# Cross-attention with an expert layer on one core: tokens sorted by expert, norm and gate moved into attention, two heads per pass of the score matmuls

## The chip, the cores and the metric

The kernel runs on 1 core of one Trainium2 chip. The metric is the device time of one execution in microseconds (us), the median of several runs. A core has five engines with instruction streams of their own: TensorE (PE; PEld is its weight load), VectorE (DVE), ScalarE (ACT), GpSimd (POOL) and SyncE (SP), which here only issues DMAs. They wait for each other through semaphores.

## The reference

x and ctx are 8 batches of 512 tokens with 256 features. Sixteen heads of 16 features, eight experts of 256 x 256.

```python
q = layernorm(x) @ Wq.T + bq;  k = ctx @ Wk.T + bk;  v = ctx @ Wv.T + bv
z = softmax(q k^T per head, no scaling) v          # heads of 16
y = z + layernorm(x)
x1 = x + (layernorm(y) * gamma + beta)
xf = layernorm(x1)
e = argmax(xf @ gate_w.T)                          # one of 8, the first at a tie
out = x1 + xf + xf @ expert_w[e].T
```

In this kernel the heads' outputs for (group of 4 heads, 512 queries) are laid out as one tile of 128 tokens, so that attention group G yields the token tile G: 32 groups of four heads (`GALL`), 32 token tiles (`NT`).

## The kernel before, in words

Products that need float32 accuracy are split in parts. A float32 operand becomes a high part (fp32r) and a rest, and three matmuls (high x high, rest x high, high x rest) make the product; for attention scores the q and k operands are cut into three bf16 parts each, stacked on the rows: six blocks of 16 rows (96 rows, `ROWS`), and three rows more for the shift (99, `SROWS`), in one matmul.

**Phase 1, projections** (`phase1`, one batch at a time, a loop with two batches per turn): VectorE takes the statistics of x and normalises it (L765 to L782), TensorE projects k (L1133, L1138), v and q (L1073), ScalarE makes the high parts (L611) and the middle parts (L622), VectorE the rests (L793), GpSimd the low bf16 parts (L483) and the rest of ctx (L459). SP stores the parts to DRAM (`op_scr`, L336) and loads them back in the stacked layout (`load_op`, L360).

**Phase 2, attention** (`phase2`, for each group G of four heads): the row maxima come first and from scores of their own. `score` (L1106) makes two 128 x 512 score tiles per unit, VectorE reduces each unit of 1024 columns (L799), eight units a group, two groups ahead. The maxima are transposed (L805), cut in three bf16 parts (L628, L464 to L469), stored and fetched as three rows of `q_op` by SP (`store_shift`, `fetch_shift`), so that the second score matmul, `shifted` (L1199), yields scores minus their maximum with keys on the partitions. ScalarE takes the exponential (L710), `attend` (L1211) multiplies with the values: four heads side by side in column tiles of 32, accumulated over four key tiles in one bank; a column of ones gives the sum. The order on TensorE is written out by hand in `phase2`: for each head h, `st(h,0) mx(h,0,0) st(h,1) mx(h,0,1) st(h,2) attend(G-1, key tile h) mx(h,1,0) st(h,3) mx(h,1,1)`. Score tiles go in head order: exponentials of a group are kept whole, and the values are applied one group later. ScalarE copies the result out (L694), VectorE transposes it (L878) and inverts the sum (L881), GpSimd adds z (`add_z`, L521, L526).

**Phase 3, experts** (`phase3`, for each of 32 token tiles): VectorE normalises y (L919) and x1 (L919 again), GpSimd applies gamma, beta and the residual (L553, L555, L560), TensorE transposes xf (L1254), multiplies with the gate (L1269) and with **all eight experts** (`expert_pair`, L1261: 4 x 6 matmuls of 128 x 512), VectorE finds the best expert (`choose`, L976 to L987) and mixes (L1002, L1005), ScalarE and GpSimd take the last two experts (L738, L570). SP loads x and stores the result. All experts' weights are cut into high and rest by VectorE at the end of attention (L957, L969).

## Time and profile before

| | us |
|---|---|
| median of 3 runs (693.38 to 695.66) | 695.49 |
| span of the profiled execution, first to last instruction | 691.7 |
| phase 1, to the first row maxima of group 1 | 0 to about 102 |
| attention, to the last exponential | about 110 to 482.6 |
| experts, first to last | 488.8 to 691.7 |

The profiled execution's own time is not given apart from its span. The profile lists busy time by engine; the granted clock is 1.00 when TensorE runs at 2.4 GHz and 0.50 at 1.2 GHz. Matmuls are pipelined, so the mean duration of one (392 ns) is longer than the distance between two (0.22 us).

### The profile page before, as it was taken

How to read it: one execution, taken by the hardware profiler on the slowest of the kernel's cores; microseconds unless marked ns; L12 is line 12 of the kernel's file. 1: busy time of each engine (PE TensorE's matmuls, PEld its weight loads, DVE VectorE, ACT ScalarE, POOL GpSimd, SP SyncE). 2: the span in 40 equal slices, each digit the busy share in tenths (PEclk: the TensorE clock that was granted, in tenths of full speed). 3: DMA queues.
4: the chain of work that ended last, by engine and by line, in shares of the span. 5: the costliest groups of instructions: out<-in, count | busy, mean ns of one | idle time of the engine just before them, and what ended most of it. 6: DMA issues, size and time to landing. Idle time of an engine off the chain costs nothing.

```text
span 691.7 us, 13773 instructions
## 1 busy us (share of the span) xinstructions
PE 655.9 (95%) x3456; PEld 339.6 (49%) x3456; DVE 612.6 (89%) x1167; ACT 424.2 (61%) x860; POOL 318.5 (46%) x459
## 2 busy tenths in 40 slices
PE   5989879999999999999999999987999999999997
PEld 4877742323222222222222222221688888888886
DVE  5999979898989898989898899886899999989987
ACT  5867656777777777777777777788232323233231
POOL 6665644121212121221212121226698888888882
PEclk9999987999999999999999999999999999999999
DMA  8679865323132313132222223501011111111100
GB/s 249 222 249 293 258 184 143 94 51 94 51 95 50 93 50 93 50 85 57 80 63 74 69 64 79 170 3 26 19 44 45 45 45 43 33 45 45 45 31 24
DMA packets 62793, 61.48 MB, mean 89 GB/s; under 512 B 26416, under 2 KB 54320, under 8 KB 62512
## 3 DMA queue, kind: packets, MB, share of 16 engines
q1 hardware_dynamic: 62768, 61.19, 30.3%
q8 instruction: 11, 0.18, 0.1%
q14 instruction: 14, 0.11, 0.1%
HBM read 41.49 MB, written 19.66 MB: 88 GB/s over the span
## 4 chain that ended last, share of the span: by engine, by line
PE 81%; DVE 9%; issue 4%; ACT 2%; DMA 2%; POOL 1%; SPq 1%; DVEq 0%; POOLq 0%; ACTq 0%
PE ps L1261 25%; PE ps L1211 18%; PE ps L1106 17%; PE ps L1199 15%; DVE row_max L799 3%; PE ps L1073 2%; PE ps L1269 2%; PE ps L1254 1%; DMA work<-in_x 1%; ACT work L710 1%; DVE xnT_lo L846 1%; DVE work L793 1%; DVE zT L782 1%; PE ps L1133 1%; DVE bn L765 1%
## 5 line engine op out<-in xcount | busy, mean ns | idle before, releaser
L799 DVE TENSOR_REDUCE row_max<-ps 128x2 f32<-128x1024 f32 x256 | 301.8, 1210 | 39.5 <-PE ps L1106 39.4
L710 ACT ACTIVATE work<-ps 128x512 f32<-128x512 f32 x512 | 271.3, 603 | 84.1 <-PE ps L1199 83.1
L1106 PE MATMUL ps<-k_op,q_op 96*128 96x512 bf16 x512 | 197.1, 392 | 6.8 <-DVE row_max L799 3.5
L1199 PE MATMUL ps<-q_op,k_op 99*128 99x512 bf16 x512 | 193.9, 383 | 7.0 <-ACT work L710 6.3
L1211 PE MATMUL ps<-work,v_aug 128*32 128x512 f32 x1024 | 136.0, 604 | 3.4 <-issue 2.2
L1106 PEld LDWEIGHTS ps<-k_op,q_op 96*128 96x128 bf16 x512 | 49.2, 98 | 165.0 <-DVE row_max L799 114.0
L1261 PE MATMUL ps<-experts_hi,xfT_hi 128*128 128x512 f32 x256 | 105.2, 411 | 0.0
L1261 PE MATMUL ps<-experts_lo,xfT_hi 128*128 128x512 f32 x256 | 100.7, 393 | 0.0
L1261 PE MATMUL ps<-experts_hi,xfT_lo 128*128 128x512 f32 x256 | 100.7, 393 | 0.0
L1199 PEld LDWEIGHTS ps<-q_op,k_op 99*128 99x128 bf16 x512 | 49.7, 98 | 62.8 <-ACT work L710 21.3
L521 POOL TENSOR_TENSOR z_sb<-zt,recip 128x256 f32<-128x256 f32 x32 | 23.8, 745 | 112.1 <-DVE recip L881 112.1
L464 POOL TENSOR_TENSOR shift_rest<-shift,shift_parts 128x32 f32<-128x32 f32 x32 | 7.8, 245 | 145.7 <-ACT shift L629 145.7
L1005 DVE SCALAR_TENSOR_TENSOR k_op<-ps,k_op 128x256 f32<-128x256 f32 x162 | 68.9, 473 | 1.5 <-PE ps L1261 1.4
L738 ACT ACTIVATE work<-ps,k_op 128x256 f32<-128x256 f32 x62 | 26.1, 472 | 60.6 <-PE ps L1261 60.6
L1261 PEld LDWEIGHTS ps<-experts_lo,xfT_hi 128*128 128x128 f32 x256 | 48.0, 188 | 10.5
L1261 PEld LDWEIGHTS ps<-experts_hi,xfT_hi 128*128 128x128 f32 x256 | 48.2, 188 | 8.5
L1261 PEld LDWEIGHTS ps<-experts_hi,xfT_lo 128*128 128x128 f32 x256 | 48.3, 189 | 8.3
L570 POOL TENSOR_TENSOR k_op<-k_op,work 128x256 f32<-128x256 f32 x62 | 45.9, 740 | 6.6 <-POOL k_op L570 2.1
L1211 PEld LDWEIGHTS ps<-work,v_aug 128*32 128x32 f32 x1024 | 20.6, 108 | 57.2 <-ACT work L710 38.8
L728 ACT ACTIVATE work<-ps 128x256 f32<-128x256 f32 x32 | 12.3, 384 | 58.7 <-PE ps L1254 58.7
L483 POOL TENSOR_TENSOR work<-work 128x1024 bf16<-128x1024 f32 x16 | 34.6, 2163 | 28.2 <-ACT work L622 28.2
L878 DVE STREAM_TRANSPOSE zt<-zT 128x256 f32<-128x256 f32 x64 | 38.3, 603 | 0.1
(104 smaller groups left out, 850.9 us busy)
## 6 DMA issues: line engine op xcount, KB each, us to landing
op_scr<-work SPq DMA_DIRECT2D x56, 256.0 KB, 2.6
q_op<-op_scr SPq DMA_DIRECT2D x96, 128.0 KB, 2.6
k_op<-op_scr SPq DMA_DIRECT2D x96, 128.0 KB, 2.7
work<-in_ctxT SPq DMA_DIRECT2D x8, 512.0 KB, 4.7
work<-in_x SPq DMA_DIRECT2D x8, 512.0 KB, 5.5
q_op<-in_x SPq DMA_DIRECT2D x32, 128.0 KB, 2.1
out<-k_op SPq DMA_DIRECT2D x32, 128.0 KB, 1.7
v_all<-in_expertT SPq DMA_DIRECT2D x1, 2048.0 KB, 8.5
```

Source lines behind the costliest of these rows:

```text
L483: nc.gpsimd.tensor_tensor(parts[j][:, side, 2, :, :], rest[:, side, :, :], parts[j][:, side, 1, :, :], ALU.subtract).then_inc(lo_done[side ...
L521: nc.gpsimd.tensor_tensor(z_sb[:, i, :, :], zt[:, i, :, 0:DH], recip[:, i, :].rearrange("p (c a) -> p c a", a=1).broadcast_to([P, DH, DH]) ...
L570: nc.gpsimd.tensor_tensor((even, result)[e][j], even[j], scaled[j][:, e, :], ALU.add).then_inc(sum_done, 1)
L710: nc.scalar.activation(probs[:, g % 2, h, kt, :], st_bank(TT * (HG * g + h) + kt), ACT.Exp).then_inc(exp_done, 1)
L738: nc.scalar.activation(scaled[j][:, e, :], ps[:, E // 2 - 1, e * D:(e + 1) * D], ACT.Copy, scale=chosen[j][:, MIX + e:MIX + e + 1]).then_i ...
L799: nc.vector.reduce_max(row_max[:, i, 2 * unit:2 * unit + 2], mx_bank(G, unit), AX_X).then_inc(max_done, 1)
L878: nc.vector.transpose(zt[:, i, half, :], zT[:, i, :].rearrange("p (a c) -> p c a", c=DH)[:, half]).then_inc(zt_done, 1)
L1005: nc.vector.scalar_tensor_tensor(total, out_e, chosen[j][:, e:e + 1], total, ALU.mult, ALU.add).then_inc(mix_done, 1)
L1106: ins = nc.tensor.matmul(mx_bank(G, unit)[:, qt % 2, :], q_op[0:ROWS, hd, qt * P:(qt + 1) * P], k_op[0:ROWS, hd, :], start=True, stop=True)
L1199: nc.tensor.matmul(st_bank(n), k_op[0:SROWS, hd, kt * P:(kt + 1) * P], q_op[0:SROWS, hd, :], start=True, stop=True).then_inc(st_ready, 1)
L1211: ins = nc.tensor.matmul(ps[2 * DH * h:2 * DH * (h + 1), ZT_BANK, :], v_aug[:, i, kt, h, :], probs[:, i, h, kt, :], start=(kt == 0), stop= ...
L1261: ins = nc.tensor.matmul(dst, l[:, j, c, :], r[:, c, cols], start=(n == 0), stop=(n == len(passes) - 1))
```

## The change

The loops over batches of attention and experts become straight code. In substance:

1. **Operands of the scores in two float32r parts instead of three bf16 parts.** Three blocks of 16 rows (high x high, high x low, low x high), 48 rows, and 2 for the shift. Even heads lie on partitions 0 to 49, odd ones on 64 to 113. ScalarE's `middle_part` and GpSimd's `low_part` are gone; VectorE writes the low part directly (`take_low`). The stores are 2 a side instead of 3 and 4, in float32; a group is loaded by 8 DMAs instead of 6.
2. **Attention in key-tile order.** A step is one key tile of four heads; three steps of exponentials are kept instead of two groups. A unit of maxima holds one query tile of two heads.
3. **The value matmuls of a step stand behind the last score matmul of the next step.**
4. **Norm, residual, transposes and gate inside attention**: x1 of a tile is made on GpSimd with power -1/2 in place of ScalarE's square root; every fourth group has transposes of x1, a gate matmul with the mean removed from the gate's weights, and places in the sorted order (`ranks_of`, matmuls with an upper triangle and ones).
5. **Tokens sorted by expert**: GpSimd scatters the rows of x1 (257 words, the last the row number) into a DRAM buffer with a region for each expert (`scatter`, an indirect DMA for each tile); a table of bases and experts is made on VectorE; then 40 tiles of 128 sorted rows, in pairs, are loaded, normalised, transposed and multiplied with **one** expert each, whose place is read into a register, and scattered to the output.

```diff
-Q_STORED, Q_PAIRS = (1, 0, 2), (0, 0, 1)
-K_STORED, K_PAIRS = (2, 0, 1, 0), (1, 2, 0)
+Q_LOADS = ((0, 16, 0), (16, 48, 0))
+K_LOADS = ((0, 32, 0), (32, 48, 0))
...
-    ROWS = NBLK * DH
-    SROWS = ROWS + 3
+    ROWS = 3 * DH
+    SROWS = ROWS + 2
+    HALF = P // 2
+    NS = NT + E
+    STEPS = 3
+    XR, RR = 4, 6
...
+            def score_unit(G, g, unit):
...
+                for par in (1, 0):
+                    rows_of = slice(HALF * par, HALF * par + ROWS)
+                    ins = nc.tensor.matmul(bank[:, par, :], q_op[rows_of, pair, qt * P:(qt + 1) * P], k_op[rows_of, pair, :],
+                                           start=True, stop=True)
...
+            for G in range(GALL):
+                for kt in range(TT):
+                    shifted(G, kt, 0)
+                    if G + 2 < GALL:
+                        score_unit(G + 2, (G + 2) % NG, 2 * kt)
+                    if G >= 6 and G % 4 == 2 and kt == 3:
+                        gates((G - 6) // 4)
+                    if G >= 7 and G % 4 == 3 and kt == 2:
+                        ranks_of((G - 7) // 4)
+                    shifted(G, kt, 1)
+                    shifted(G, kt, 2)
+                    if G + 2 < GALL:
+                        score_unit(G + 2, (G + 2) % NG, 2 * kt + 1)
+                    shifted(G, kt, 3)
+                    if TT * G + kt >= 1:
+                        attend(TT * G + kt - 1)
+                    if G >= 6 and G % 4 == 2 and kt < 2:
+                        transpose_x1((G - 6) // 4, kt)
```

GpSimd in attention, and after it:

```diff
+            for G in range(GALL):
+                if G + 1 < GALL:
+                    low_shift(G + 1, (G + 1) % 2)
+                    copy_v(G + 1)
+                if G >= 2:
+                    y_scale(G - 2)
+                    make_x1(G - 2)
+                if G >= 8 and G % 4 == 0:
+                    scatter((G - 8) // 4)
+                if 20 <= G < 20 + E:
+                    cut_expert(G - 20)
+                if G >= 1:
+                    add_z(G - 1)
...
+            def row_scales(q):
...
+                nc.gpsimd.tensor_scalar(rs4[:, i, 3, :], mv4[:, i, :, 1], EPS, None, ALU.add).then_inc(row_eps, 1)
+                nc.gpsimd.tensor_scalar(rs4[:, i, 1, :], mv4[:, i, :, 0], -1.0, None, ALU.mult).then_inc(row_neg, 1)
+                pool.wait_ge(row_eps, q + 1)
+                nc.gpsimd.tensor_tensor(rs4[:, i, 0, :], rs4[:, i, 3, :], neg_half[:, :], ALU.pow).then_inc(row_rstd, 1)
...
+                nc.gpsimd.tensor_tensor(rs4[:, i, 2, :], rs4[:, i, 0, :], rs4[:, i, 1, :], ALU.mult).then_inc(row_scale, 1)
+                nc.gpsimd.tensor_scalar(rs4[:, i, 3, :], rs4[:, i, 0, :], 1.0, None, ALU.add).then_inc(row_scale, 1)
+
+            def store_rows(q):
+                pool.wait_ge(result_done, q + 1)
+                pool.wait_ge(targets, q + 1)
+                for i in (2 * q, 2 * q + 1):
+                    nc.gpsimd.indirect_dma_start(out_rows, bass.IndirectOffsetOnAxis(ap=out_at[:, i % RR:i % RR + 1], axis=0),
+                                                 results[i % RR], None, bounds_check=NT * P - 1, oob_is_err=False
+                                                 ).then_inc(out_stored[i % RR], LOADS)
+
+            row_scales(0)
+            row_scales(1)
+            for q in range(NS // 2):
+                store_rows(q)
+                if q + 2 < NS // 2:
+                    row_scales(q + 2)
```

The sorted stage on SP, ScalarE, VectorE and TensorE:

```diff
+            def load_row(i):
+                base = sp.value_load(base_tab[0:1, i:i + 1], min_val=0, max_val=E * REGION - P)
+                if i >= RR:
+                    sp.wait_ge(out_stored[i % RR], LOADS * (i // RR))
+                sp.dma_start(row_in[i % RR], sorted_scr[bass.ds(base, P), :]).then_inc(row_loaded[i % RR], LOADS)
...
+            normalize(0)
+            for q in range(NS // 2):
+                high_xfT(q)
+                keep_sum(q)
+                if q + 1 < NS // 2:
+                    normalize(q + 1)
...
+            for q in range(2):
+                row_bn(q)
+                row_targets(q)
+                row_aggr(q)
+            for q in range(NS // 2):
+                low_xfT(q)
+                if q + 2 < NS // 2:
+                    row_bn(q + 2)
+                    row_targets(q + 2)
+                    row_aggr(q + 2)
+                finish(q)
...
+            def mix(q):
+                i = q % 2
+                starts_at = [pe.value_load(expert_tab[0:1, 2 * q + j:2 * q + j + 1], min_val=0, max_val=(E - 1) * D) for j in range(2)]
...
+                for j in range(2):
+                    cols = bass.ds(starts_at[j], D)
+                    passes = [(l[:, i, j, c, :], r[:, c, cols]) for c in range(KC)
+                              for l, r in ((xfT_hi3, experts_hi), (xfT_lo3, experts_hi), (xfT_hi3, experts_lo))]
+                    ins = thirds(ps[:, MIX_BANKS[q % 3], j * D:(j + 1) * D], passes)
+                ins.then_inc(mixed, 1)
...
+            transpose_rows(0)
+            for q in range(NS // 2):
+                if q + 1 < NS // 2:
+                    transpose_rows(q + 1)
+                mix(q)
```

`row_bn` waits for the two loads of its pair and takes bn_stats of each; `row_aggr` aggregates both; `finish` waits for `mixed` and adds the kept sum (128 x 512 from PSUM); `normalize` is two activations of 128 x 256, `keep_sum` two more, `high_xfT` one of 128 x 512; `low_xfT` is one pass of 128 x 512 on VectorE; `transpose_rows` is four 128 x 128 transposes. There are 6 slots for loaded rows and for results (`RR`), and two buffers for each of the things between.

## Rows read from the trace of the kernel before

**Rows 1.** The page's busy times by engine, whole span

```profile
PE 655.9 (95%) x3456; PEld 339.6 (49%) x3456; DVE 612.6 (89%) x1167; ACT 424.2 (61%) x860; POOL 318.5 (46%) x459
```

**Rows 2.** Windows: from:to, length, busy us of PE, PEld, DVE, ACT, POOL, clock, DMA share, GB/s

```profile
60.00:81.00 21.00, 18.94 (x114) 16.33 (x113) 20.84 (x43) 15.39 (x21) 13.35 (x7) 1.00 0.85 264
...
292.80:339.20 46.40, 45.75 (x256) 13.58 (x255) 41.86 (x49) 35.86 (x76) 9.96 (x24) 1.00 0.27 71
...
512.00:680.00 168.00, 167.86 (x813) 138.09 (x813) 152.98 (x508) 52.63 (x137) 141.29 (x188) 1.00 0.14 41
```

**Rows 3.** Chain of waits in order of time: start, us, what

```profile
297.46 1.00 PE ps L1211 x8
...
298.78 0.22 PE ps L1199
...
391.05 1.00 PE ps L1211 x8
```

**Rows 4.** Groups by line: shapes, count, busy us, mean ns, idle before

```profile
L799 DVE TENSOR_REDUCE row_max<-ps 128x2 f32<-128x1024 f32 x256 | 301.8, 1210 | 39.5 <-PE ps L1106 39.4
L1211 PE MATMUL ps<-work,v_aug 128*32 128x512 f32 x1024 | 136.0, 604 | 3.4 <-issue 2.2
```

**Rows 5.** Groups by line, VectorE

```profile
L878 DVE STREAM_TRANSPOSE zt<-zT 128x256 f32<-128x256 f32 x64 | 38.3, 603 | 0.1
L928 DVE BATCH_NORM_STATS2 bn<-normed 128x6 f32 x26 | 10.7, 413 | 0.0
L904 DVE BATCH_NORM_AGGREGATE mv<-bn 128x2 f32<-128x6 f32 x64 | 7.9, 164 | 0.1
L979 DVE SCALAR_TENSOR_TENSOR k_op<-ps,k_op,rank_weight 128x8 f32<-128x8 f32 x32 | 7.2, 226 | 1.1
```

**Rows 6.** Groups by line: the first of 60 to 81 us, the second of the span

```profile
L782 DVE TENSOR_SCALAR zT<-work,mv,rstd 128x256 f32<-128x256 f32 x5 | 4.7, 984 | 0.1
...
L919 DVE TENSOR_SCALAR q_op<-normed,mv,rstd 128x256 f32 x26 | 11.5, 442 | 0.0
```

**Rows 7.** Chain of waits, timeline and groups: matmuls, transposes, PSUM pass, ScalarE pass

```profile
44.65 2.83 PE ps L1073 x24
...
499.24 2.76 PE ps L1261 x12
...
64.75 1.04 PE L1150 MATMUL ps<-identity,zT 128*128 128x128 f32 x8
...
L855 DVE TENSOR_TENSOR v_all<-ps,bias_v 128x512 f32 x8 | 5.1, 676 | 0.0
...
L730 ACT ACTIVATE xfT_hi<-work 128x256 fp32r<-128x256 f32 x32 | 13.4, 418 | 1.0
```

**Rows 8.** Groups by line, GpSimd

```profile
L521 POOL TENSOR_TENSOR z_sb<-zt,recip 128x256 f32<-128x256 f32 x32 | 23.8, 745 | 112.1 <-DVE recip L881 112.1
L464 POOL TENSOR_TENSOR shift_rest<-shift,shift_parts 128x32 f32<-128x32 f32 x32 | 7.8, 245 | 145.7 <-ACT shift L629 145.7
```

**Rows 9.** DMA issues: count, KB, median us to landing; SyncE's timeline: start, us

```profile
q_op<-in_x SPq DMA_DIRECT2D x32, 128.0 KB, 2.1
out<-k_op SPq DMA_DIRECT2D x32, 128.0 KB, 1.7
...
sh_scr<-shift_parts SPq DMA_DIRECT2D x32, 24.0 KB, 1.7
...
561.15 0.35 SPq L434 DMA_DIRECT2D out<-k_op  x1
```

**Rows 10.** Windows around the clock's fall, columns as in rows 2

```profile
97.60:101.50 3.90, 1.23 (x5) 0.25 (x6) 3.90 (x4) 3.83 (x6) 1.86 (x1) 0.84 0.29 93
103.00:110.00 7.00, 5.86 (x12) 0.78 (x12) 7.00 (x7) 2.34 (x2) 5.76 (x5) 0.50 0.55 155
```

**Rows 11.** Timeline at the end of attention: start, us, engine, line

```profile
481.97 0.60 ACT L710 ACTIVATE work<-ps 128x512 f32<-128x512 f32 x1 [0.33 <-PE ps L1199]
...
488.80 0.47 PE L1261 MATMUL ps<-experts_hi,xfT_hi 128*128 128x512 f32 x1
```

More of the change, by code:

```diff
@@ new lines, in xattn_ffn_kernel @@
+        steps = work[:, 8048:8048 + NS]
+        lane_int = work[:, 8088:8089].bitcast(I32)
+        tied, ranks, places, own = [take(TT * E).rearrange("p (t e) -> p t e", e=E) for _ in range(4)]
+        best, first = take(TT), take(TT)
+        dest = take(2 * TT).bitcast(I32).rearrange("p (i t) -> p i t", i=2)
+        base_tab, expert_tab = take(NS).bitcast(I32), take(NS).bitcast(I32)
+        base, again, penalty = take(NS), take(NS), take(NS)
+        out_at = take(RR).bitcast(I32)
+        mean_ones = zt[:, 0, 0:4, :].rearrange("p c d -> p (c d)")
@@ new lines, in xattn_ffn_kernel @@
+        mv4 = mv4[:, 0:8].rearrange("p (i j w) -> p i j w", i=2, j=2)
+        rs4 = rs4[:, 0:16].rearrange("p (i w j) -> p i w j", i=2, w=4)
+        at += 72
+        counts, blocks, ends, ends_all, grow, grow2, total2 = [k_free[:, at + E * i:at + E * (i + 1)] for i in range(7)]
+        at += 7 * E
+        over = work[:, 0:E * NT].rearrange("p (e k) -> p e k", e=E)
+        under = work[:, 512:512 + E * E].rearrange("p (e k) -> p e k", e=E)
+        past = work[:, 1024:1024 + NS * (E - 1)].rearrange("p (i e) -> p i e", e=E - 1)
@@ L443, in _ @@
+            for i in range(NS):
+                load_row(i)
         @block.gpsimd
@@ new lines, in _ @@
+            y_bn(GALL - 2)
+            y_aggr(GALL - 2)
+            for step in range(3):
+                token_major(GALL - 1, step)
+            T = NT - 1
+            row = normed[:, T, :]
+            y_bn(T)
+            y_aggr(T)
+            dve.wait_ge(y_rstd, 2 * NT)
+            nc.vector.tensor_scalar(row, row, rs3[:, T % 2, 1:2], rs3[:, T % 2, 0:1], ALU.add, ALU.mult).then_inc(u_done, 1)
+            dve.wait_ge(u_done, NT)
+            nc.vector.tensor_tensor(row, row, gamma_bc[:, :], ALU.mult).then_inc(u_gamma, 1)
@@ new lines, in _ @@
+            dve.wait_ge(tab, 3)
+            nc.vector.reduce_sum(blocks, over, AX_X).then_inc(tab, 1)
+            dve.wait_ge(tab, 4)
+            nc.vector.tensor_tensor(under, below[:, :, :], along(blocks, E), ALU.mult).then_inc(tab, 1)
+            nc.vector.tensor_scalar(grow, blocks, -float(P), float(REGION), ALU.mult, ALU.add).then_inc(tab, 1)
+            dve.wait_ge(tab, 6)
+            nc.vector.reduce_sum(ends, under, AX_X).then_inc(tab, 1)
+            dve.wait_ge(tab, 7)
+            nc.vector.tensor_scalar(ends_all, ends, float(P), None, ALU.mult).then_inc(tab, 1)
@@ L1336 @@
         "identity_in": np.eye(P, dtype=np.float32),
+        "upper_in": np.triu(np.ones((P, P), dtype=np.float32), 1),
     }
```

1141 lines of the change are left out of this document (567 added, 574 removed).

## Prediction, written before the changed kernel was timed

> **What bounds the kernel now.** I read the busy shares first [rows 1]: TensorE leads with 95%, VectorE follows with 89%. A share over the whole span hides the stages, so the windows came next [rows 2]. Projection (to about 101 us): VectorE is busy 20.84 of 21 us, TensorE 18.94. Attention: TensorE is busy 45.75 of 46.4 us, VectorE 41.86, ScalarE 35.86, GpSimd 9.96. Expert stage: TensorE 167.86 of 168 us. The chain of waits shows the length of an attention group: eight groups lie between two value bursts at 297.46 and 391.05 [rows 3], so one takes 93.59 / 8 = 11.70 us. It is four steps of eight score matmuls at 0.22 and a value burst of 1.00. The expert stage runs from 488.80 [rows 11] to the end at 691.7: 203 us, 32 tiles of 24 matmuls at 2.76 / 12 = 0.23 [rows 7], about 6.2 us a tile.
>
> **Projection.** The third bf16 part goes, and with it a ScalarE and a GpSimd pass per side and batch. VectorE's own work stays. But the normalising tensor_scalar takes 0.98 us here beside GpSimd's passes and 0.44 elsewhere [rows 6]; 4 a batch at 0.5 less would bring VectorE from 10.4 to 8.5 us. TensorE's 18.94 / 2 = 9.5 us is then next. Bounds per batch: 0 and 1.0 us; GpSimd keeps its pass over ctx, so I take 0.7, times 6 repeated batches: -4 us. The float32 stores hide where the bf16 ones did: one DMA less per side, DMA share 0.85 in that window. The first score matmuls no longer wait for the removed pass; what is late next is VectorE's run of 16 maxima, which is unchanged: -1 us.
>
> **Attention.** Six blocks of bf16 become three of float32r, 48 rows (50 with the shift), two heads on the two halves of the rows. The order in a step is half 0, 1, 0, 1, 0, 1, 0, 1, so neighbours can run side by side. The nearest row is the value burst: four column tiles, 8 matmuls of 604 ns mean in 1.00 us [rows 3, 4]. With overlap a pair costs 0.23, a step 4 x 0.23 + 1.00 + 0.17 around the burst = 2.1 us, a group 8.4. TensorE is then no longer the bound. VectorE is: 41.86 / 46.4 x 11.70 = 10.56 us, plus bn_stats 0.4, its memset and aggregate 0.2 [rows 5], plus for each batch ten small operations of gate and ranking at 0.18 (between 0.16 and 0.23 [rows 5]), 0.45 a group: 11.6 us. For waits on TensorE around the value burst I add 0.15: 11.75 us against 11.70. Bounds: 11.5 and 12.2 (no overlap: 4 x (8 x 0.235 + 1.17)). 30 groups: +1.5 us (-6 to +15). GpSimd takes residual, scale and four 128x256 passes at 0.75 [rows 8] plus one scatter a group, 6 to 7 us in all of 11.7: hidden, unless a late shift correction holds SP's store and fetch of the shift, and through them TensorE. ScalarE loses one 128x32 copy and gains half a PSUM copy a group: hidden below 9.3 us. SP's 6 parts become 8 loads, and a residual load each group: 4.7 us of issue, hidden. In the last two groups VectorE's cut of the expert weights and the shift queued behind it disappear: they took about 21.8 us and should take two groups paced by ScalarE, 9.04 busy (35.86 / 46.4 x 11.70 [rows 2]) and some 9.8 with its waits: -2.2 us. All value matmuls but one step are done when the last exponential ends, at 482.57 now [rows 11], then at 482.6 - 4 - 1 + 1.5 - 2.2 = 476.9; the last burst ends at **478.0**.
>
> **From there to the first result.** All of this is serial: ScalarE's copy, transposes and reciprocal 2.3; GpSimd's z 1.6; statistics and scale 1.4; tile 31's four passes on VectorE 1.9; transposes and copy 1.5; gate 1.5; choice 1.3; ranks 0.7; destination 1.0 (13.2 so far). Then GpSimd issues four indirect scatters, 4g, with g the time that one holds its queue; landing 2.0; the first pair's load 2.6; statistics 1.4; scales 1.0; normalise 0.9; transpose 1.2; high part, basis and the second pair's normalise 2.3; its transposes 1.4; the first mix 2.9; the sum 0.8. The table of bases, some 4 to 5 us on VectorE, lies beside the scatters. Total 29.8 + 4g.
> No row shows g. From below: SP's issue of the same 128 KB, 0.35 us [rows 9]; from above: one GpSimd pass over 1024 columns, 2.15 us (2.9 times the 0.745 of 256 columns [rows 8]). The work is a list of 128 rows whose places are read from SBUF, not a pass over columns; I take 1.0, nearer to the issue: 33.8 us in all.
>
> **The sorted stage.** 40 tiles in 20 pairs. Engine by engine a pair is cheap: TensorE 12 matmuls of 256 columns at 2.83 / 24 = 0.118 and four transposes at 0.13, 2.0 us [rows 7]; VectorE 2.8 and ScalarE 2.3 (four to six passes of 0.42 to 0.68 [rows 5, 7]); GpSimd 1.0 + 2g. But the pairs wait for each other in two rings.
> Ring A: VectorE's `finish(q+1)` stands behind `row_bn(q+3)`; those rows are loaded by SP only after `out_stored` of pair q. Finish, two stores 2g, landing 1.8, load 2.2 (out 1.7, in 2.1 median [rows 9]), second bn_stats 0.4, targets 0.2, aggregate 0.4, sum 0.7, wake-ups 0.3: 6.0 + 2g.
> Ring B: `row_scales(q+2)` stands behind `store_rows(q)` on GpSimd, and `mix(q+1)` behind `transpose_rows(q+2)` on TensorE. 2g, scales 1.0 (five tiny operations, at most 0.245 each [rows 8]), two normalises 0.8 [rows 7], transposes 0.8, mix 1.4 + 0.25, sum 0.7, wake-ups 0.4, and two register loads of expert offsets behind which the mix queues; no row shows them, and between nothing and the 1.7 us of the smallest round trip [rows 9] I take 0.6, near the lower end as they run beside the transposes: 5.9 + 2g at the full clock. A TensorE busy 2.0 of 8 us will hardly keep it: after a stretch at 1.23 of 3.9 us the granted clock was 0.50 (1.2 GHz) [rows 10]. Then transposes (1.4) and mix (2.9) double and cover the register loads: 7.15 + 2g.
> With g = 1.0 the period is 9.15 us. Eighteen periods from the first sum give 478.0 + 33.8 + 164.7 = 676.5; the last pair follows 3.5 us later, stores and landing 3.8: span 683.8, against 691.7 now. The median of the runs (695.49) is 3.8 above this profiled span; I carry that: **688 us**.
> Weighed against this: for a software-generated DMA the Trainium skill, "DMA: Bandwidth & Descriptors", Anatomy of one DMA, gives about 2.0 us fixed plus bytes / 436e3, an estimate of 2.3 us for 128 KB where the out row shows 1.7. By it ring A becomes 6.5 + 2g, still under ring B, and the last store and scatter bring the sum to 689 us; no run here shows such a DMA yet.
>
> **The rivals.**
> *Cheaper ring.* g = 0.7 and the full clock make ring A 7.4 us, 18 x 1.75 + 3 = 34 us less: about 653. For it: the queued mixes may hold the clock; against it: [rows 10].
> *Dearer scatter (slower).* Each indirect DMA holds GpSimd longer than 1.0. The slope is 2 x 18 + 6 = 42 us per us of g, so from g = 1.17 the kernel is slower than before; g = 2.0 gives 730. For it: GpSimd's passes are slow per column [rows 8]; against: here it works through 128 rows, not columns.
> *TensorE stays the bound in attention.* If the two row halves do not overlap, a group takes 12.2: +14 us, 702. It decides when a pair costs over (2.93 - 1.17) / 4 = 0.44. For: nothing in this trace tiles rows; against: column tiles overlap [rows 3]. "TensorE: Matmul & The Clock Gate", Part 3, in the Trainium skill has four row tiles of 32 rows at 3.07 times; as an estimate that makes a pair 0.3, and the group stays VectorE's.
> *The rings do not bind.* If the waits are looser than I read them, the slowest engine sets about 4.5 us a pair: 604. Also the case where the change does less than it says (the sort gives all 40 padded tiles whatever the gate chooses; no tile is skipped), which is already in my 20 pairs.
>
> **How the numbers follow.** 0.3% is 2.1 us, about what a measurement of this kernel can tell from none. Forecast case (g 0.8 to 1.2, half clock) 0.36, of which 0.25 faster, 0.06 same, 0.05 slower; cheaper ring 0.29; rings not binding 0.05; dearer scatter 0.19; attention bound by TensorE 0.11, of which 0.02 same. Faster 0.59, same 0.08, slower 0.33. Most of the chance lies on both sides, so the forecast case's own range is 680 to 697. The range of 8 in 10 leaves out the loose rings, the lowest g with a full clock, and the dearest g with a slow attention: 650 to 732.
>
> **What would show it.** Value bursts eight groups apart by 94 us, score matmuls of a pair starting together, VectorE busy over 95% in attention. The last burst near 478. GpSimd rows of the indirect DMA near 1 us. Sums 128x512 on VectorE 9.15 us apart, each bn_stats just before it released by a DMA or idle, the granted clock 0.50 there. I am wrong if the pair period is under 7 or over 11, if the clock stays at 1.00 in the sorted stage, or if the group length leaves 11.5 to 12.2.

## The result and the profile after

Slower: 789.03 us (787.33 to 796.64, 3 runs) against 695.49, ratio 1.1386 (95% interval 1.1307 to 1.1465). That lies outside the range of the prediction and on the other side. The profiled execution spans 787.2 us.

The page of the changed kernel: busy time by engine, the clock in 40 slices of 19.7 us, and two groups of GpSimd's indirect DMAs.

```profile
PE 575.0 (73%) x3052; PEld 307.0 (39%) x3052; DVE 484.8 (62%) x903; ACT 406.0 (52%) x768; POOL 328.2 (42%) x613
...
PEclk9999959999787995897979879996555555555555
...
L688 POOL DMA_INDIRECT out<-q_free,work x40 | 40.9, 1022 | 145.4 <-DVE q_free L1158 139.3
...
L634 POOL DMA_INDIRECT sorted_scr<-rows,work x32 | 32.3, 1009 | 13.1 <-issue 8.6
```

No engine leads any more [rows 1] (TensorE 73%, VectorE 62%), and the clock, 1.00 in attention before [rows 2], dips again and again and stays near 0.5 at the end. An indirect DMA holds GpSimd for 1.02 us: the unknown g of the prediction was right.

Laying the prediction's marks beside the trace says where the 103.4 us between the forecast span (683.8) and this one lie:

| stretch | forecast | measured | difference |
|---|---|---|---|
| to the end of the last value burst | 478.0 | 531.3 | +53.3 |
| from there to the end of the first sum | 33.8 | 38.8 | +5.0 |
| 18 periods of a pair | 18 x 9.15 | 18 x 11.22 | +37.2 |
| the last pair | 3.5 | 4.45 | +0.9 |
| from the last sum to the end | 3.8 | 10.8 | +7.0 |

So there are two large causes to look for, one in attention and one in the sorted stage.

Projection and attention in windows of the changed kernel, columns as in rows 2:

```profile
60.00:81.00 21.00, 21.00 (x124) 18.28 (x123) 18.26 (x46) 12.54 (x18) 4.79 (x2) 1.00 0.96 325
...
293.90:297.70 3.80, 3.42 (x28) 2.50 (x29) 2.64 (x6) 1.28 (x3) 1.37 (x3) 1.00 0.09 31
...
300.00:321.00 21.00, 20.66 (x83) 7.61 (x82) 14.45 (x26) 11.49 (x24) 6.26 (x13) 0.50 0.28 73
...
120.00:520.00 400.00, 376.17 (x2108) 153.53 (x2104) 325.80 (x502) 278.91 (x554) 201.16 (x365) 0.88 0.32 86
```

The same kernel's timeline, first a step at the full clock, then the gate of a batch:

```profile
152.19 1.06 PE L1318 MATMUL ps<-work,v_aug 128*32 128x512 f32 x8
153.18 0.50 PE L1303 MATMUL ps<-q_op,k_op 50*128 50x512 f32 x1
153.19 0.73 PE L1198 MATMUL ps<-k_op,q_op 48*128 48x512 f32 x2
153.53 0.61 PE L1303 MATMUL ps<-q_op,k_op 50*128 50x512 f32 x2
...
163.06 1.06 PE L1318 MATMUL ps<-work,v_aug 128*32 128x512 f32 x8
...
294.55 1.17 DVE L884 TENSOR_REDUCE row_max<-ps 128x2 f32<-128x1024 f32 x1
294.63 1.92 PE L1338 MATMUL ps<-gate_mid,work 128*128 128x8 f32 x16 [0.39 <-ACT work L792]
...
296.59 0.19 DVE L995 TENSOR_REDUCE work<-ps 128x4 f32<-128x32 f32 x1 [0.87 <-PE ps L1338]
...
297.01 1.57 ACT L792 ACTIVATE work<-ps 128x512 f32<-128x512 f32 x3 [2.37 <-PE ps L1303]
...
297.26 1.23 DVE L884 TENSOR_REDUCE row_max<-ps 128x2 f32<-128x1024 f32 x1 [0.25 <-PE ps L1198]
```

Two matmuls on the two row halves start together (153.18 and 153.19), the next pair 0.33 to 0.35 us later, and four steps take 163.06 - 152.19 = 10.87 us (durations overlap in these rows, so distances go from start to start). At the full clock attention is faster than the 11.70 of before and than my 11.75. But at 294.63 the gate's small matmuls start in a bank that belongs to the maxima. Between its maxima of 294.55 and 297.26 VectorE does almost nothing, ScalarE waits 2.37 us, and right behind it, from 298, the clock is at 0.50 for 24 us. There the spacing of the bursts grows to 17.2 us a group. In half-microsecond windows there are nine such falls in attention behind the first one, 98 us together. A tenth stands at the first exponentials, 97 to 121 us; the kernel before dips at the same place [rows 10], for about 14 us.

What stands just ahead of the nine falls? Five begin 1.2 to 3.4 us after one of the gate's blocks starts (falls at 189, 243, 298, 353 and 465; behind the two blocks of 410 and 516 there is none). Two begin right behind TensorE's longest waits for the maxima, 2.07 us at 388 and 2.03 at 443; there VectorE is late because its statistics waited for GpSimd's addition:

```profile
388.21 0.43 DVE L975 BATCH_NORM_STATS2 bn<-rows 128x6 f32<-128x256 f32 x1 [3.05 <-POOL rows L599]
...
389.82 0.50 PE L1198 MATMUL ps<-k_op,q_op 48*128 48x512 f32 x2 [2.07 <-DVE row_max L884]
```

The other two (199 and 226) have only waits of 0.84 and 0.47 us ahead of them.

The chain of waits over one pair of the sorted stage (changed kernel), some links left out: start, us, what.

```profile
660.88 1.06 issue
661.94 0.97 POOL out L688
...
663.54 0.68 issue
...
665.18 0.59 ACT k_free L822
...
665.82 1.12 PE ps L1388 x4
666.94 0.54 issue
667.48 2.94 PE ps L1178 x12
...
670.44 0.70 DVE q_free L1158
...
671.20 0.51 issue
...
671.94 0.33 POOL out L688
```

It is ring B, in the order of the forecast, at half clock: the sum 0.70, then 0.80 until the first indirect DMA starts, two of them with a gap of 0.30 between (2.36), five tiny operations on GpSimd 1.7 (one of them, the power, 0.72), two normalises 1.10, transposes 1.12, register loads 0.54, mix 2.94. No transfer's landing is in it.

### The profile page after: what moved, and what is told of

It is laid out like the page before. It is cut to its first block, busy times and chain, and to the rows that moved or that the text cites. A ratio compares the mean times of both kernels' runs of the same rounds, so it can differ in the third digit from the quotient of the medians.

```text
span 787.2 us, 10407 instructions
## 1 busy us (share of the span) xinstructions
PE 575.0 (73%) x3052; PEld 307.0 (39%) x3052; DVE 484.8 (62%) x903; ACT 406.0 (52%) x768; POOL 328.2 (42%) x613
## 4 chain that ended last, share of the span: by engine, by line
PE 48%; DVE 16%; issue 15%; POOL 13%; ACT 3%; DMA 2%; SPq 1%; POOLq 0%; DVEq 0%
PE ps L1178 13%; PE ps L1318 11%; DVE row_max L884 10%; PE ps L1303 9%; PE ps L1198 5%; POOL sorted_scr L634 3%; POOL out L688 3%; PE ps L1388 3%; PE ps L1338 2%; DVE q_free L1158 2%; DVE zt L968 2%; ACT k_free L822 2%; PE ps L1224 2%; PE ps L1329 1%; PE ps L1229 1%
## 5 line engine op out<-in xcount | busy, mean ns | idle before, releaser
L1303 PE MATMUL ps<-q_op,k_op 50*128 50x512 f32 x512 | 207.4, 505 | 5.8 <-ACT work L792 1.6
L1198 PE MATMUL ps<-k_op,q_op 48*128 48x512 f32 x512 | 177.4, 509 | 23.1 <-DVE row_max L884 22.8
L1303 PEld LDWEIGHTS ps<-q_op,k_op 50*128 50x128 f32 x512 | 94.9, 212 | 159.9 <-ACT work L792 93.8
L688 POOL DMA_INDIRECT out<-q_free,work x40 | 40.9, 1022 | 145.4 <-DVE q_free L1158 139.3
L1198 PEld LDWEIGHTS ps<-k_op,q_op 48*128 48x128 f32 x512 | 79.5, 216 | 51.4 <-DVE row_max L884 44.4
L1388 PEld LDWEIGHTS ps<-identity,k_free 128*128 128x128 f32 x80 | 14.4, 218 | 146.2 <-ACT k_free L822 130.6
L968 DVE STREAM_TRANSPOSE zt<-zT 128x256 f32<-128x256 f32 x64 | 38.8, 610 | 9.2 <-ACT zT L782 9.2
L1178 PE MATMUL ps<-experts_hi,xfT_hi 128*128 x80 | 36.1, 452 | 9.6 <-issue 8.9
L634 POOL DMA_INDIRECT sorted_scr<-rows,work x32 | 32.3, 1009 | 13.1 <-issue 8.6
L1178 PE MATMUL ps<-experts_hi,xfT_lo 128*128 x80 | 33.0, 412 | 0.0
L1178 PE MATMUL ps<-experts_lo,xfT_hi 128*128 x80 | 32.7, 409 | 0.0
L1178 PEld LDWEIGHTS ps<-experts_hi,xfT_hi 128*128 128x128 f32 x80 | 25.4, 318 | 17.4 <-issue 17.4
```

The lines of the kernel that those rows point to most:

```text
L634: nc.gpsimd.indirect_dma_start(sorted_scr, bass.IndirectOffsetOnAxis(ap=dest[:, b % 2, t:t + 1], axis=0), rows[:, TT * b + t, :], None).th ...
L688: nc.gpsimd.indirect_dma_start(out_rows, bass.IndirectOffsetOnAxis(ap=out_at[:, i % RR:i % RR + 1], axis=0), results[i % RR], None, bounds ...
L968: nc.vector.transpose(zt[:, i, half, :], zT[:, i, :].rearrange("p (a c) -> p c a", c=DH)[:, half]).then_inc(zt_done, 1)
L1178: ins = nc.tensor.matmul(dst, l, r, start=(n == 0), stop=(n == len(pairs) - 1))
L1198: ins = nc.tensor.matmul(bank[:, par, :], q_op[rows_of, pair, qt * P:(qt + 1) * P], k_op[rows_of, pair, :], start=True, stop=True)
L1303: nc.tensor.matmul(bank, k_op[rows_of, pair, kt * P:(kt + 1) * P], q_op[rows_of, pair, :], start=True, stop=True).then_inc(st_ready, 1)
```

## Experiments

Read in each: the end of the last value burst, the falls of the clock in attention behind the first (windows of 0.5 us), and the spacing of the sums. Each row is one profiled execution. Four kernels here have the changed kernel's attention untouched; their last bursts end at 531.3, 524.3, 520.9 and 531.8, so a single profile tells attention's end to some 10 us.

| kernel | last burst ends | falls, us at half clock | pair, us | span |
|---|---|---|---|---|
| changed kernel | 531.3 | 9, 98 | 11.2 | 787.2 |
| a_gate_out | 465.7 | 2, 11 | 11.2 | 769.5 |
| a_rank_out | 503.3 | 6, 68 | 11.2 | 795.0 |
| a_scatter_out | 519.9 | 9, 87 | 11.2 | 802.1 |
| a_pool_late | 527.3 | 10, 100 | 11.2 | 782.8 |
| a_dup50 | 538.1 | 6, 71 | 11.2 | 792.8 |
| a_gate_st | 504.0 | 4, 48 | 11.2 | 758.0 |
| a_out_small | 474.0 | 3, 17 | 11.2 | 777.3 |
| a_out_pause | 490.3 | 7, 67 | 11.2 | 793.2 |
| a_out_large | 484.8 | 2, 34 | 11.2 | 788.0 |
| a_out_attend | 486.7 | 1, 11 | 11.2 | 789.6 |
| s_order | 524.3 | 8, 68 | 9.0 | 739.2 |
| s_order_load | 520.9 | 9, 73 | 6.3 | 687.6 |
| s_hold | 531.8 | 11, 99 | 10.0 to 11.3 | 781.6 |

**Everything that was moved into attention but the norm, out again.**

```diff
-                    if G >= 6 and G % 4 == 2 and kt == 3:
-                        gates((G - 6) // 4)
-                    if G >= 7 and G % 4 == 3 and kt == 2:
-                        ranks_of((G - 7) // 4)
...
+            for b in range(B):
+                for half in range(2):
+                    transpose_x1(b, half)
+                gates(b)
+                ranks_of(b)
```

(the same on ScalarE and VectorE, and all scatters behind attention)

> The gate, the choice and the ranks of all eight batches and all scatters stand behind attention instead of in it (the norm stays in it). Theory A: the pauses around the gate's 16 small matmuls and the ranking (five or six of the nine falls follow them directly) let the clock fall; then those falls go and the last value burst ends between 485 and 505 us instead of 530.2. Theory B (less of the array worked, whatever pauses there are): as many falls as before, last burst within 8 us of 522 (only the work itself is gone). The part behind attention grows by some 60 to 90 us in either case; sorted stage 11.2 us a pair.

465.7, earlier than the window of theory A: all groups but three (14.2, 11.4 and 16.5) take 10.5 to 10.9 us, and one fall (at 318 us) lies inside attention, another at its very end. The window, and the waits of TensorE from 120 to 460 us, here and then in the changed kernel:

```profile
120.00:460.00 340.00, 320.49 (x1944) 120.76 (x1940) 316.73 (x449) 273.94 (x553) 182.63 (x350) 0.99 0.34 92
```

```profile
PE ps L1196 <- DVE row_max L881: 9.4, 29, 0.4
PE ps L1301 <- DMA q_op<-sh_scr: 4.5, 2, 4.1
```

```profile
PE ps L1198 <- DVE row_max L884: 14.5, 24, 2.1
```

TensorE is busy 320.49 of 340 us here, 94.3%, and 376.17 of 400 in the changed kernel, 94.0%: the same share, at a clock of 0.99 here and 0.88 there. The mean share doesn't tell them apart; the length of TensorE's single waits for the maxima (0.4 us at most here, up to 2.1 there) and the gate's blocks do.

The fall at 318 has a cause of its own, which I had overlooked: TensorE stands still for 4.10 us from 316.9, because the fetch of the shift starts 8 us behind its store (316.95 against 308.98; 1.6 to 4.2 us in all other groups), and the 2 MB load of the experts' weights was issued just before and landed at 313.1:

```profile
304.41 0.43 SPq L492 DMA_DIRECT2D v_all<-in_expertT  x1
...
308.98 0.39 SPq L439 DMA_DIRECT2D sh_scr<-shift_parts  x1
316.95 2.75 SPq L447 DMA_DIRECT2D q_op<-sh_scr  x4
```

The same wait stands in a_out_pause (3.8 us), a_out_attend (3.6), a_gate_st (2.3), a_out_large (2.0), best2 (1.4) and a_out_small (1.3), each within about 4 us of a fall between 322 and 333 (in a_out_small the fall comes first), so that one fall is not owed to what those runs change. That the load delays the shift is read from these times; no run moved the load.

The part behind attention grew (first sum at 551.6, 86 us behind the last burst instead of 38), which eats most of the gain.

**Which of the moved parts.** Scatters alone behind attention (`dest` with a place for every batch), then ranks and scatters:

> The gate and the ranks stay in attention; only the indirect scatters of batches 0 to 6 (four indirect DMAs on GpSimd, about 5.5 us in every fourth group) stand behind it. Taking gate, ranks and scatters out together brought the last value burst from 531 to 466 us. If the scatters hold GpSimd so that the additions and with them VectorE come late: last burst below 490. If the gate and its wait on VectorE are the cause, the scatters change little: 515 to 532.

> Only the gate stays in attention (16 small matmuls in one of the banks of the row maxima, for which VectorE waits, and the comparison with the best); ranks, places and scatters of all batches stand behind it. If the gate's block between two maxima is the cause (VectorE stands still for about 2 us, TensorE does 2.3 us of 8-column matmuls, and the clock falls right behind): last burst 505 to 530. If ranks and scatters are: below 485.

519.9 and 503.3. The first is hardly under the 521 to 532 of unchanged attention: the scatters cost little, and the run can't say how little. The second lies 2 us below the window that was named for the gate and far above the other. From it to 465.7 the gate with its transposes costs about 38 us, and ranks and scatters together the other 18 to 28. A gate group at full clock is 13.96 us in the run a_rank_out, 3.1 above 10.87 (its transposes, which begin a little ahead of it, counted in), seven times 22 us; the rest, 16, I put down to the lower clock (68 us of it here, 11 in a_gate_out). Here too five of the seven gate blocks have a fall behind them.

**GpSimd's order.** `scatter` and `cut_expert` behind `add_z` in each group.

> On GpSimd the scatters of a batch and the cutting of an expert (2.4 us and 4.4 us of GpSimd in a group) stand behind the addition of attention's result instead of ahead of it. Theory A: in groups 9, 21 and 25 VectorE's statistics wait up to 3 us for that addition, TensorE then waits 0.4 to 2.1 us for VectorE's maxima, and the clock falls at 226, 390 and 445 us; then these three falls go and the last burst ends 15 to 25 us earlier than 530.2. Theory B: the falls come without these waits; last burst within 4 us of 530.

527.3, ten falls: none of the gain of theory A. But the run did not take the pauses away, it moved them. VectorE's waits for GpSimd's addition went from 12.0 us to 1.2 and TensorE's longest wait for the maxima from 2.1 us to 0.8; GpSimd's part of the shift now stands behind the two jobs instead, and TensorE waits for the shift:

```profile
PE ps L1303 <- DMA q_op<-sh_scr: 6.5, 6, 2.1
```

Two of these waits (1.97 us from 382.7, 2.11 from 441.7) have a fall behind them at 386 and 444, as the waits for the maxima had. So this run says nothing against those waits as a cause.

**More work for TensorE in each step.**

```diff
+                for again in range(2 if h == 3 else 1):
```

> Every step of attention issues its last shifted score matmul (50 rows x 512 columns) twice, into the same bank; the result is the same, TensorE gets 0.2 us more work a step, 26 us in all. Theory A: the clock falls because TensorE's idle moments (about 5% of attention, waits for VectorE) add up in places; then the extra work fills them, at most three falls are left after the first one, groups at full clock take 10.9 to 11.3 us and the last value burst ends before 500 us (530.2 in the changed kernel). Theory B: what counts is that matmuls of 48 and 50 rows, two at a time, work the array less, idle or not; then the nine falls stay, half-clock groups take about 19 us instead of 17.2, and the last burst ends after 535 us. Sorted stage: unchanged, 11.2 us a pair.

538.1, as theory B had it, but for another reason. The falls went from nine to six, 98 to 71 us (the unchanged attentions lie between 68 and 99), so the run can't show that the added work holds the clock; the groups at full clock take 11.43 us instead of 10.87, though, 17 us over 31 groups, since TensorE now sets the pace (busy 44.25 of 45.00 us from 140 to 185, VectorE 41.58). Here the filling cost more than it saved.

**What lets the clock fall.** On the base of a_gate_out (465.7, falls at 318 and 462), three things at the places of the gate, all of them work whose results nobody uses. In a_out_small eight matmuls of 8 columns, in a_out_pause two more maxima of the same bank on VectorE, in a_out_large ten more full score matmuls.

```diff
+                if G >= 6 and G % 4 == 2 and kt == 3 and h == 1:
+                    for n in range(8):
+                        nc.tensor.matmul(bank[:, n * E:(n + 1) * E], identity[:, :], gate_mid[:, n % KC, :], start=True, stop=True)
```

```diff
+                if known(G) and G >= 8 and G % 4 == 0 and unit == 6:
+                    nc.vector.reduce_max(best[:, 0:2], mx_bank("mx", G, unit), AX_X)
+                    nc.vector.reduce_max(first[:, 0:2], mx_bank("mx", G, unit), AX_X)
```

```diff
+                for n in range(11 if G >= 6 and G % 4 == 2 and kt == 3 and h == 1 else 1):
```

> Gate, ranks and scatters behind attention (10.87 us a group, last burst 466), and in each of the seven groups where the gate stood, 8 float32 matmuls of 8 columns (16 rows of the trace) on constants ahead of the last step's second shifted score; no engine waits for their results but through the order on TensorE. Theory A (the small matmuls leave the array nearly without work, and that lets the clock fall): four to seven falls right behind them, last burst over 485. Theory B (the standstill of VectorE behind the gate's bank does it): groups of 12 to 13 us there, at most two falls, last burst 474 to 482.

> The same base, and six times VectorE takes the seventh maxima of a group three times (2.4 us more), so that the scores and TensorE stand still behind it; no small matmuls. Theory A: no more than two falls, last burst 478 to 484 (6 x 2.4 on top of 466). Theory B: four or more falls behind these pauses, last burst over 490.

> The same base, and at the place of the gate ten more score matmuls of 50 rows x 512 columns into the same bank (10 x 0.22 = 2.2 us). Both theories: groups of 12.5 to 13.1 us there without a fall, last burst 477 to 482; if the clock falls here as well, neither the small columns nor a standstill of TensorE is the reason, but VectorE's and ScalarE's being late behind it.

In a_out_pause TensorE's waits from 120 to 460 us are

```profile
PE ps L1199 <- DVE row_max L884: 15.8, 32, 1.4
PE ps L1304 <- DMA q_op<-sh_scr: 4.0, 2, 3.8
```

Behind all six pauses the clock falls (184, 235, 280, 331, 379, 426 us; a seventh fall at 478 has no pause ahead of it). Five of the six have a standstill of TensorE of 1.42 to 1.44 us just ahead; the one at 331 has the wait for the shift, 3.8 us, that the base has too. Last burst 490.3, 24.6 behind the base: 14.4 us of it are the added maxima, the other 10 the clock. Behind the seven blocks of small matmuls it falls three times (275, 323, 370; the second near the base's own fall), last burst 474.0. In a_out_large it falls at 327, behind the wait for the shift and not behind a block, and for 31 us at 453, where the maxima run out; last burst 484.8, a little over its window. So among these three, standstills of TensorE of 1.4 us bring a fall each time, small matmuls sometimes, full matmuls of the same length hardly. Theory B of the first, a little loosely (three falls instead of two), and of the second. What they don't separate is the changed kernel's own gate, where VectorE's standstill and the small matmuls come together and TensorE is not idle but at its small matmuls.

**The gate through other banks.** Gate and rank counts go into the ring of the shifted scores, in two halves, and ScalarE copies them out, so that VectorE is never kept from its maxima.

```diff
-                bank = mx_bank("gt", b)
+                bank = free_bank("gt", b, half)
...
+                nc.scalar.activation(gate_sb[:, half * n:(half + 1) * n], st_bank("gt", b, half)[:, 0:n], ACT.Copy).then_inc(exp_done, 1)
```

> Everything stays in attention, but the gate's 16 small matmuls are cut in two halves in two steps and write to the banks of the shifted scores, and so do the rank counts a group later; ScalarE copies the results out, and VectorE reads the copies when it comes to them, so neither waits for the other. Scatters one group later. If the wait between VectorE and TensorE around the gate's bank is the cause: groups near 11 us throughout, at most two falls of the clock after the first, last burst 470 to 485. If the small matmuls as such let the clock fall, wherever they stand: falls of 7 to 10 us after each gate remain, last burst over 500.

504.0, in the second window by its time, but with four falls and none of the pattern named for it: of the fourteen half blocks of the gate one (at 479) has a fall behind it. Two falls (173 and 333) stand behind waits of TensorE for the shift, 1.9 and 2.3 us, and one (429) behind a wait of 1.0 us for the maxima. Groups with the transposes and the gate take 13.15 us even without a fall, since 3.6 us of TensorE work (transposes 2 x 0.66, gate 2.3) stand in one group; that is the part that my prediction hadn't costed at all.

**The place of the value matmuls** (on the base of a_gate_out): the burst in the middle of the step's eight score matmuls, not behind the last.

> The run with gate, ranks and scatters behind attention, and the value matmuls of the step before moved from behind the step's last score matmul to the middle of its eight. Theory A: VectorE sets the group at 10.87 us; in the new place TensorE meets exponentials that are not done, waits for ScalarE, and the maxima come late: 11.1 us or more a group, falls of the clock come back. Theory B: the place does not matter once VectorE sets the pace: 10.8 to 10.95 us a group.

11.60 us a group: the time of theory A without its falls (one, behind the wait for the shift). So the place of the value matmuls, item 3 of the change, is worth 0.73 us a group, 21 us in all (486.7 against 465.7).

**Sorted stage: the ring taken apart.**

```diff
-                store_rows(q)
                 if q + 2 < NS // 2:
                     row_scales(q + 2)
+                store_rows(q)
```

> On GpSimd the scales of pair q+2 stand ahead of the stores of pair q. Theory A: the period of 11.25 us is the ring sum 0.7, wake 0.8, two indirect DMAs 2.4, scales 1.7, normalise 1.1, transposes 1.1, register loads 0.4, mix 2.9; without the stores in that ring the next one sets the period, finish, stores, landing, load, statistics: 9.0 to 9.6 us a pair, some 35 us in all off the end. Theory B: GpSimd's indirect DMAs or the loads themselves pace the stage: 11.0 us or more a pair still. Attention: unchanged, last burst 525 to 536.

9.0 us a pair in the mean of 18 (most 8.7 to 9.1, two at 10.5), at the lower end of the window, and a span of 739.2. Its chain of waits:

```profile
647.78 2.27 DMA out<-q_free,work
650.22 2.05 DMA k_free<-sorted_scr
...
655.17 2.52 DMA out<-q_free,work
...
657.87 0.34 SPq L501
658.26 0.28 SPq L498
...
659.32 2.02 DMA k_free<-sorted_scr
```

Now ring A sets the pace, the landing of the store, then the load, then statistics and scales: in its chain 7.4 us in one turn, 10.5 in the next, in which SyncE's register loads and issues stand between (657.69 to 659.32). Next, the load freed from the landing:

```diff
-                    sp.wait_ge(out_stored[i % RR], LOADS * (i // RR))
+                    sp.wait_ge(result_done, (i - RR) // 2 + 1)
```

(and twelve places for the row numbers)

> Beside the scales ahead of the stores, SyncE's load of a pair's rows waits for the sum of the pair three before it, not for the landing of its stores; the row numbers get twelve places instead of six. Theory A: what sets 8.9 us a pair in the run with the scales ahead is the ring sum 0.7, wake 0.8, two stores 2.4, landing 2, load 2.2, statistics and targets 0.9; without stores and landing in it the pair falls to GpSimd's own work (wake 0.8, two indirect DMAs with a gap 2.4, scales 1.7) or to the ring without them: 5.0 to 6.3 us, another 50 to 70 us off the end. Theory B: the DMA engines or the loads' own landing pace it: over 7.5 us.

As theory A, at the upper end: 4.8 and 7.5 us in turn, 6.3 in the mean, and a span of 687.6 us with all of attention's loss still in it. What is left is a ring over two pairs, 12.7 us long (603.19 to 615.91 in the chain): the load of a pair waits for the sum of three pairs before and takes 3.3 us, and statistics, scales, normalise, transposes, mix and sum follow it.

```profile
611.45 3.31 DMA k_free<-sorted_scr
```

**The clock in the sorted stage.** Behind each mix 20 matmuls of 512 columns on constants.

> The changed kernel with 20 matmuls of 512 columns on constants behind the mix of each pair, results unused, only to keep TensorE at work in the sorted stage. They are 4.4 us at 2.4 GHz and 8.8 us at 1.2 GHz. Theory A (the clock is at its lower level because TensorE works 4 of 11 us, and transposes and mix, 4.0 us of the ring, would take 2.0 at the upper one): the granted clock is 1.00 and the period 9.2 to 9.8 us instead of 11.25. Theory B: the clock stays at 0.50; the extra work then lengthens the period to 12 us or more.

Neither quite: mean clock 0.84, periods between 10.0 and 11.3. The window, and the chain in a pair at the full clock:

```profile
580.00:760.00 180.00, 136.45 (x600) 78.32 (x598) 40.14 (x130) 43.79 (x82) 60.46 (x119) 0.84 0.15 45
```

```profile
652.42 0.67 PE ps L1388 x4
653.11 0.61 ACT xfT_hi L838
653.72 0.30 issue
654.01 1.70 PE ps L1178 x12
```

Transposes and mix shrink from 4.1 to 2.4 us, but ScalarE's copy, hidden before, enters the chain with 0.6: about 1.2 us a pair (11.2 against the shortest periods of 10.0) is what the lower clock costs, the 1.25 of the forecast (7.15 against 5.9). The order of the instructions costs nearly twice that (2.2, s_order).

**What beats both kernels.** best1 joins a_gate_st and s_order_load; best2 puts transposes and gate of a batch into four groups, one half in each, and gives the rows twelve slots.

> The gate's and the ranks' results through the shifted scores' banks, the scales ahead of the stores, the loads behind the sums: three edits that were measured one by one. If the stages add: 758.0 - (206 - 117) = about 669 us of span, 672 us, 3.5% below the kernel before. If the earlier loads and stores meet something new: over 680.

> Like the last, but the transposes and the gate's matmuls of a batch lie in four groups, one half in each, and the sorted stage has twelve slots for rows instead of six. Theory A (TensorE's extra 3.6 us in one group lengthen it from 10.9 to 13.2; spread, each fits in what VectorE leaves free): no group without a fall over 11.8 us, last burst 475 to 492. In the sorted stage loads no longer pace every second pair: 5.6 to 6.0 us a pair instead of 6.15. Together some 650 to 660 us. Theory B (small matmuls let the clock fall anyway): falls in attention as before, last burst over 498, 665 to 675 us.

best1: 673.93 us (667.91 to 678.43, 4 runs), ratio to the kernel before 0.9645 (0.9589 to 0.97); the stages add, 672 was expected. best2: **659.16 us** (657.81 to 661.47, 4 runs), ratio 0.9486 (0.9462 to 0.951), 5% faster than before. Its page:

```profile
PE 535.0 (82%) x3052; PEld 287.0 (44%) x3052; DVE 483.7 (74%) x903; ACT 406.3 (62%) x792; POOL 329.9 (50%) x613
...
PEclk9999995799999999999979997999996558585856
```

Three falls are left in attention (20 us), groups without a fall take 10.8 to 12.6 us, one 14.1, where theory A had 11.8 at most, and the last burst ends at 497.8, 6 us later than its window. The spread parts do not all fit in what VectorE leaves free; the sum, 659, is in the range of theory A all the same. The sums come 5.7 us apart (102.3 us for 18 periods).

## Why the prediction was wrong

**Projection: right in sum.** Forecast: the first exponential 5 us earlier. Measured: at 106.8 instead of 111.2, 4.4 earlier. A batch takes 9.3 us instead of 10.55, 1.25 less and not 0.7, because the normalising pass did fall to its short time beside a quieter GpSimd (4.79 of 21 us busy, 13.35 before [rows 2]) and TensorE became the bound (21.00 of 21 us in the first window above; the DMA share is 0.96 there, but from 40 to 90 us TensorE waits for no DMA):

```profile
L870 DVE TENSOR_SCALAR work<-work,mv,rstd 128x256 f32<-128x256 f32 x4 | 1.4, 407 | 0.0
```

against 984 ns in [rows 6]. But the first batch comes 3.2 us later (xnT_lo of the first batch at 19.01 instead of 15.79), which I had not looked at.

**Attention: the step that failed.** I gave the moved gate and ranking "ten small operations at 0.18, 0.45 a group" on VectorE. Their TensorE part, eight transposes of 128 columns and eight matmuls of 8 columns (16 rows of the trace) a batch, 3.6 us, was in no term of the sum, though I had listed a gate of 1.5 us in the part behind attention; and of the wait that comes with it I did not ask who is queued behind. The gate takes one of the two places (of two banks each) of the maxima, so VectorE, which by my own sum set the pace, stands still for it. Between a_rank_out and a_gate_out lie 38 us for the gate with its transposes; gate, ranks and scatters together cost 66 us. The bound was named rightly: without them a group is 10.87 us and VectorE's, in four groups of a_gate_out without a fall:

```profile
200.00:243.50 43.50, 41.85 (x258) 15.88 (x260) 43.00 (x61) 35.70 (x74) 22.15 (x44) 1.00 0.33 90
```

Its size was not, under my lower bound of 11.5: VectorE is busy 43.00 / 4 = 10.75 us of a group. My sum without the gate's 0.45 is 11.15, so 0.4 too much: statistics and aggregate take 0.34 and 0.09 us from their start to that of the next pass (200.35 to 200.69, 201.82 to 201.91), where I added 0.6, and the rest lies in the 10.56 of before.

**The clock in attention: not foreseen.** I treated the clock as a matter of the sorted stage. In attention 98 us at half clock, where a group takes 17.2 us instead of 10.87, lose at most 98 x (1 - 10.87 / 17.2) = 36 us, an estimate. From the other side: four groups of a batch without a fall take 12.65, 13.44, 12.11 and 10.89 us (the last three behind the gate of 410, the first from another batch), 5.6 more than 4 x 10.87, seven times 39 us, which leaves some 27 of the 66 that a_gate_out gets back for the clock (a_gate_out has 11 us of falls itself). Rows that could have warned were there [rows 10]: the clock had fallen in attention's first microseconds, where TensorE waited for VectorE's maxima. Once VectorE sets the pace, its delays come back to TensorE, as the waits of 2.07 and 2.03 us show.

**The rival of the row halves fell.** A pair takes 0.33 to 0.35 us, under the 0.44 at which it decides; I had 0.23 in the sum. The Trainium skill, "TensorE: Matmul & The Clock Gate", Part 3, has 3.07 times for four row tiles, from which I had worked out 0.3 as an estimate: for the two tiles of 48 and 50 rows here the trace has 0.33, near it.

**From the last burst to the first sum: 5.0 short** (38.8 instead of 33.8; my terms add to 29.7 and not 29.8, which changes nothing). The clock is low here too (0.55 from 536 to 546), and the gate's matmuls take 3.6 us where I had 1.5; four scatters with their gaps and the landing take 6.7 instead of 6.0, SyncE's register loads and the first load 4.1 instead of 2.6, the scales 1.8 instead of 1.0.

**The sorted stage, the second step that failed: the right ring, its terms short.** Ring B at half clock, as forecast; 11.2 us instead of 9.15, over the 11 that I had named as the sign of being wrong. Not g (1.02 against 1.0), but what stands around it: 0.80 from the sum to the first indirect DMA and 0.30 between the two, where I had 0.4 for all wake-ups and none in the stores (+0.8 together); scales 1.7 instead of 1.0 (the power alone 0.72, where my row was a subtraction of 0.245); normalises 1.1 instead of 0.8; register loads 0.5 that I held for hidden at half clock; transposes 0.3 less. s_order shows that ring A was real too: 9.0 against my 6.0 + 2g = 8.0. For its DMA I had weighed the Trainium skill, "DMA: Bandwidth & Descriptors", Anatomy of one DMA, 2.3 us as an estimate; the landing of an indirect DMA in the changed kernel is

```profile
out<-q_free,work POOLq DMA_INDIRECT x16, 2.4
```

for sixteen of them between 661 and 750 us, so the page was nearer than the 1.8 that I took. (The scatters of attention took 3.0.)

**The rival that the kernel gets slower** had the right sign and the wrong mechanism: its price hung on g, and g was 1.02. What made it slower, the standstill in attention and the links around the indirect DMAs, stood in no rival.

**The end** was 7.0 us short: from the last sum two indirect DMAs, until 779.5, the second landed at 780.6, and then 6.6 us without a pass or a transfer, for which my sum had no term. The trace has in them GpSimd's closing instruction:

```profile
L86 POOLq DRAIN  x1: 5957/5957/5957, 781.1 to 781.1; - x1
```

It takes these 5.96 us in every kernel here that has indirect DMAs, and 0.84 in the kernel before.

## What to carry to other kernels

When a step moves into a stage, write down for every engine what it issues there, TensorE's small matmuls too, and for each buffer that it borrows who stands behind it; here a borrowed bank in a ring of two stopped the engine that sets the pace. Do the same when you take work away from in front of an instruction: a_pool_late moved the wait from the maxima to the shift. When a change hands the bound from TensorE to another engine, look at the single standstills of TensorE and not at its share, for they may cost its clock. A loop whose engines are all under half busy is likely a ring, as it was here: write it down link by link, with the time between a signal and the start of the next instruction as links of their own, and ask of each instruction whether it must stand ahead of the next pair's; two edits of order took this stage from 11.2 to 6.3 us a pair.

## What the runs showed of the hardware that I had not expected

- TensorE busy 94.3% at a mean clock of 0.99 and 94.0% at 0.88. The clock fell behind six of six stretches of 2.4 us of added maxima (five with TensorE idle for 1.4 us, one with its 3.8 us wait for the shift), and behind three of seven blocks of small matmuls, for 3 to 14 us each time; ten full matmuls of the same length had one fall near them, behind a wait of 2.0 us. So it is not the added time that does it. Each is one profile; why other waits of 0.8 to 1.0 us mostly had no fall behind them, and why some falls last 3 us and others 24, is open.
- GpSimd's indirect DMA of 128 rows of 1 KB: 1.02 us of GpSimd, 0.8 us from the signal to its start, 0.30 between two, 2.4 us from its start to landing.
- Raising 128 x 2 values to a power on GpSimd: 0.72 us, three times an addition of the same size (0.22).
- 6.6 us at the end of the program, behind the last indirect DMA's landing, 5.96 of them in GpSimd's closing DRAIN (0.84 us in the kernel before, where the span ends 0.5 us behind the landing of the last store).
